# A fused two-layer kernel: the Mamba stage gets its own prologue, a new order at the turn of a round, and four more sums on VectorE

**Profile.** How to read it: one execution, slowest core, us unless ns; L and a number is a source line. 1 busy time by engine, 2 the same in 40 slices (tenths; PEclk the granted TensorE clock), 3 DMA queues, 4 the chain that set the end, 5 groups by cost and what they waited for, 6 DMA issues and landing times. The chain is left out here.

```text
span 2615.8 us, 17465 instructions
## 1 busy us (share of the span) xinstructions
PE 2300.1 (88%) x5384; PEld 987.8 (38%) x5412; DVE 1651.6 (63%) x1991; ACT 779.9 (30%) x1161; POOL 1243.2 (48%) x544
## 2 busy tenths in 40 slices
PE   6895599898998998989888986979999998888998
PEld 2332234333333433433333432433444443343443
DVE  2276767867777786686687778653449999732000
ACT  1343333343253333343334332311330000301211
POOL 0189867767766775875776889710000000500000
PEclk8797789989988989998997998989999999989999
DMA  4133232232222223322222333201000000675321
GB/s 172 62 118 118 93 103 89 83 95 89 96 77 96 90 81 102 88 90 98 86 84 81 91 96 103 84 4 37 4 0 0 0 0 0 241 267 209 115 81 56
DMA packets 104149, 227.50 MB, mean 87 GB/s; under 512 B 14258, under 2 KB 25322, under 8 KB 97156
## 3 DMA queue, kind: packets, MB, share of 16 engines
q1 hardware_dynamic: 99220, 200.30, 23.9%
q10 hardware_dynamic: 2304, 16.78, 1.6%
q0 software_dynamic: 2544, 9.44, 0.9%
HBM read 201.83 MB, written 24.64 MB: 87 GB/s over the span
## 5 line engine op out<-in xcount | busy, mean ns | idle before, releaser
L332 POOL TENSOR_TENSOR h<-h,c_row 128x1024 f32<-128x1024 f32 x256 | 608.4, 2376 | 294.3 <-DVE h L805 280.2
L326 POOL TENSOR_TENSOR h<-du,b_row 128x1024 f32<-128x1024 f32 x256 | 603.1, 2356 | 188.7 <-DVE du L798 92.0
L805 DVE TENSOR_TENSOR_SCAN h<-ps,h 128x512 f32<-128x512 f32 x512 | 609.1, 1211 | 81.3 <-POOL h L326 49.1
L358 ACT ACTIVATE ps<-delta,a_neg 128x512 f32<-128x512 f32 x512 | 349.0, 689 | 471.6 <-DVE h L805 471.3
L495 PE MATMUL ps<-h,ident 128*128 128x512 f32 x768 | 419.4, 678 | 59.7 <-POOL h L332 35.8
L495 PE MATMUL ps<-m_act,down_w 128*128 128x512 f32 x512 | 248.0, 608 | 15.2 <-DVE m_act L837 15.1
L495 PEld LDWEIGHTS ps<-h,ident 128*128 128x128 f32 x768 | 156.5, 211 | 268.8 <-issue 192.2
L495 PE MATMUL ps<-mx,up_w 128*128 128x512 f32 x512 | 242.8, 596 | 11.6 <-DVE m_act L830 11.6
L1524 POOL MEMSET base_f<- 128x128 f32 x1 | 0.2, 204 | 518.9 <-POOLq L1061 518.9
L830 DVE SCALAR_TENSOR_TENSOR m_act<-m_act,ps 128x512 f32<-128x512 f32 x160 | 108.9, 680 | 196.8 <-ACT m_act L455 196.8
L455 ACT ACTIVATE m_act<-ps 128x512 f32<-128x512 f32 x160 | 95.5, 597 | 295.0 <-PE ps L495 295.0
(11 more groups left out here) (198 smaller groups left out, 2755.7 us busy)
## 6 DMA issues: line engine op xcount, KB each, us to landing
b_row<-bc_dram SPq DMA_DIRECT2D x256, 256.0 KB, 3.2
c_row<-bc_dram SPq DMA_DIRECT2D x256, 256.0 KB, 3.1
tw<-in_tw_dram SPq DMA_DIRECT2D x16, 1024.0 KB, 13.1
own_w<-mixed ACTq DMA_DIRECT2D x16, 1024.0 KB, 7.8
tw<-own_w SPq DMA_DIRECT2D x16, 1024.0 KB, 7.2
x_in<-in_x_dram SPq DMA_DIRECT2D x15, 1024.0 KB, 5.1
out_dram<-x_in POOLq DMA_DIRECT2D x8, 512.0 KB, 7.5
part_w<-base_part POOLq DMA_DIRECT2D x6, 512.0 KB, 6.6
```

What stands on the lines that cost most here:

```text
L326: nc.gpsimd.tensor_tensor(h[:, k % TILES], du[:, 2 * half:2 * half + 2, :], spread_over(b_row[:, k % 2, :], 2), ALU.mult)\
L332: nc.gpsimd.tensor_tensor(h[:, k % TILES], h[:, k % TILES], spread_over(c_row[:, k % 2, :], 2), ALU.mult)\
L358: A.activation(ps[:, 2 + i, :], delta[:, r % 2, c, :], ACT.Exp, scale=a_neg[:, c, n:n + 1]).then_inc(scan_scalar.sem, 1)
L805: V.tensor_tensor_scan(v, ps[:, 2 + i, :], v, 0.0, ALU.mult, ALU.add).then_inc(scan_vector.sem, 1)
```

**Timings so far.**

- time, median of 3 runs: 2610.65 us (2604.53 to 2618.46)
- the profiled execution: its own time, its span: 2617.82 us, 2615.8 us
- TensorE busy: 2300.1 us (88%)
- VectorE busy: 1651.6 us (63%)
- GpSimd busy: 1243.2 us (48%)
- ScalarE busy: 779.9 us (30%)
- mean granted TensorE clock: 0.919 of full speed

**Computes.**

```python
h = einsum('bhid,oi,od->bho', x, weighted_sum, weight)        # token mix
h = h + mamba(layernorm(h))
h = h + moe(layernorm(h))                                     # 4 shared parts + 16 experts
h = h + attention(layernorm(h))
h = h + modulated_ffn(layernorm(h))

def mamba(x):
    xz = x @ W_in;  x_in, z = split(xz)
    u = silu(conv(x_in) + conv_b)                             # 4 taps, per channel
    dt_lr, Bm, Cm = split(u @ W_xproj)
    delta = softplus(dt_lr @ W_dt + b_dt)
    dA = exp(delta * -exp(A_log))                             # 512 channels, 16 states
    h_t = dA_t * h_{t-1} + delta_t * u_t * Bm_t               # scan over 512 tokens
    y = sum_n(h * Cm) + D_skip * u
    return (y * silu(z)) @ W_out
```

**Modification.**

`prep` for image 0 gets an order and banks of its own: four banks for the x projections, four for the step-size product, which is made once there instead of twice. The first half of image 1's token mix is written behind the x projections, the second half behind the z projections; its mean, variance and scaling go into the first three steps of round 0, and in round 0 all other preparation comes four steps later (`FIRST_SHIFT`). The second half of x for image 1 is loaded into the state tiles, as that of image 0. Small constants are loaded and made ready earlier, and TensorE gets five products on a zeroed tile at the start.

In the rounds, the first x projection of image r+2 is written in front of the last expert product and the output projection of round r. The second step-size product takes one chunk in each of steps 10 to 13, and VectorE's step sizes steps 11 to 14 (before: two chunks in each of steps 11 and 12). The token mix of steps 11 and 12 and the norm behind it come one step later, the loads of x too, and the experts begin at step 15 and not 14, with one more pair in one step. The sums of steps 22 to 25 go to VectorE, which then has 12 of 32.

```diff
-ON_VECTOR = (14, 15) + tuple(range(26, KSTEP))
+ON_VECTOR = (14, 15) + tuple(range(22, KSTEP))
...
-    X_BANKS, Z_BANKS = (4, 6, 7, 4), (6, 7, 6, 7)
-
-    moe_at = [14 + j - (j >= 7) - (j >= 13) for j in range(MOE)] + [KSTEP, KSTEP + 1]
+    FIRST_SHIFT = 4
+
+    def x_bank(n, c):
+        return (4, 6, 7, 4)[c] if n else 4 + c
+
+    def z_bank(n, c):
+        return (6, 7, 6, 7)[c] if n else 2 + c % 2
+
+    def dt_bank(n, c):
+        return (4, 6, 4, 4)[c] if n else (5, 6, 7, 4)[c]
+
+    def tok_bank(n):
+        return 0 if n == 1 else 6
+
+    moe_at = [15 + j - (j >= 4) - (j >= 7) - (j >= 13) for j in range(MOE)] + [KSTEP, KSTEP + 1]
...
# SyncE, loads
-                if hi and b:
-                    sp.wait_ge(norm_tensor.sem, norm_tensor.at(b, "tok_lo"))
+                if hi and b == 1:
+                    sp.wait_ge(norm_tensor.sem, norm_tensor.at(0, "tok"))
+                elif hi and b or b == 1 or b == 2:
+                    sp.wait_ge(norm_tensor.sem, norm_tensor.at(b - 1 + hi, "tok_lo"))
...
-                dst = x_first_hi if hi and b == 0 else x_in[:]
+                dst = x_first_hi if hi and b < 2 else x_in[:]
...
-                    if k == 11 and r + 2 < B:
+                    late = 0 if r else FIRST_SHIFT
+                    if k == 12 + late and r + 2 < B:
                         load_x(r + 2, 1)
-                    if k == 16 and r + 3 < B:
+                    if k == 17 + late and r + 3 < B:
                         load_x(r + 3, 0)
...
# GpSimd, first input tile
+                elif k == 0:
+                    pool.wait_ge(norm_tensor.sem, norm_tensor.at(1, "tok"))
...
# TensorE
                 if k == 9:
-                    if n:
+                    if n >= 2:
                         pe.wait_ge(prep_vector.sem, prep_vector.at(n - 1, "zg3"))
+                        pe.wait_ge(prep_scalar.sem, prep_scalar.at(n - 1, "abs1"))
...
-                if k == 11:
+                if k == 12:
                     pe.wait_ge(x_loaded[1], n * 16 + 16)
                     tokens(1, 0, half // 2)
-                if k == 12:
+                if k == 13:
                     tokens(1, half // 2, half).then_inc(norm_tensor.sem, 1)
...
+                if n == 0:
+                    pe.wait_ge(norm_vector.sem, norm_vector.at(0, "xn"))
+                    for c in range(DC):
+                        project_in(x_bank(0, c), c)
+                    norm(1, 9)
+                    project_in(z_bank(0, 0), DC)
+                    project_in(z_bank(0, 1), DC + 1)
+                    columns()
+                    after_scalar("xd")
+                    for c in range(DC):
+                        step(c, dt_bank(0, c))
+                    after_vector("zg0")
+                    project_in(z_bank(0, 2), DC + 2)
+                    after_vector("zg1")
+                    project_in(z_bank(0, 3), DC + 3)
+                    norm(1, 12)
+                    norm(1, 13)
+                    return
...
                 if k == 8:
+                    after_vector("zg2")
+                    step(1, dt_bank(n, 1))
                     after_scalar("abs0")
-                    step(1)
-                    after_scalar("abs1")
-                    step(2)
+                    step(2, dt_bank(n, 2))
                 if k == 9:
                     after_scalar("abs2")
-                    step(3)
-                if k == 11:
+                    step(3, dt_bank(n, 3))
+                if k == 10:
                     after_scalar("abs3")
-                    step(0)
-                    after_vector("delta0")
-                    step(1)
-                if k == 12:
-                    after_vector("delta1")
-                    step(2)
-                    after_vector("delta2")
-                    step(3)
+                    step(0, 4)
+                if 11 <= k <= 13:
+                    after_vector(f"delta{k - 11}")
+                    step(k - 10, 4)
...
+            pe.wait_ge(setup_vector.sem, setup_vector.at(0, "warm"))
+            for w in range(5):
+                mm(ps[:, w % 2, :], xc[:, 0, 0:P], xc[:, 1, :], True, True)
...
                 for k in range(KSTEP + 1):
-                    if r + 1 < B:
-                        prep(r + 1, k)
+                    if r == 0 and k < 3:
+                        norm(1, 14 + k)
+                    if r + 1 < B and (k or r == 0):
+                        prep(r + 1, k - late)
                     if r + 2 < B:
-                        norm(r + 2, k)
+                        norm(r + 2, k - late)
...
                     if k and k - 1 not in ON_VECTOR:
                         sum_states(r, k - 1)
+                if r + 2 < B:
+                    prep(r + 2, 0)
                 if r:
                     expert_step(r - 1, MOE + 1)
+                else:
+                    pe.wait_ge(experts_loaded, EXPERT_LOADS)
                 project(r)
...
# VectorE
-                if k == 11:
-                    step_size(0)
-                    step_size(1)
-                if k == 12:
-                    step_size(2)
-                    step_size(3)
+                if 11 <= k <= 14:
+                    step_size(k - 11)
```

More of the change, by code:

```diff
@@ L35, with __init__ @@
 class Steps:
-    def __init__(self, sem, names):
+    def __init__(self, sem, names, first=None):
         self.sem = sem
         self.names = list(names)
+        self.first = list(first or names)
         self.index = {n: k + 1 for k, n in enumerate(self.names)}
-        assert len(self.index) == len(self.names)
+        self.first_index = {n: k + 1 for k, n in enumerate(self.first)}
+        assert len(self.index) == len(self.names) and len(self.first_index) == len(self.first)
     def at(self, rnd, name):
-        return rnd * len(self.names) + self.index[name]
+        if self.first == self.names:
+            return rnd * len(self.names) + self.index[name]
+        if rnd == 0:
+            return self.first_index[name]
+        return len(self.first) + (rnd - 1) * len(self.names) + self.index[name]
 def tok_cols(b):
@@ L248, in _ @@
             load_x(0, 0)
+            for dst, src in (
+                (taps[:], a["taps"]), (tap_b[:], a["tap_b"]), (d_skip[:], a["d_skip"]),
+                (a_neg[:], a["a_log"]), (lower[:], a["lower"]), (picks_f[:], a["picks"]),
+            ):
+                sp.dma_start(dst, src).then_inc(small_loaded, 16)
             load_x(0, 1)
@@ L306, in _ @@
                             sp.dma_start(dst, a[name].rearrange("(c p) o -> p c o", p=P)).then_inc(proj_loaded, 16)
-                    if k == 14 and r + 1 < B:
+                    if k == 14 + late and r + 1 < B:
                         store_rows(r + 1)
@@ L386, in u_gate, with columns, softplus_exp, softplus_ln @@
                     after_vector(f"conv{c}_{TAPS - 1}")
-                    A.activation(ps[:, X_BANKS[c], :], u[:, q, c, :], ACT.Tanh).then_inc(prep_scalar.sem, 1)
+                    A.activation(ps[:, x_bank(n, c), :], u[:, q, c, :], ACT.Tanh).then_inc(prep_scalar.sem, 1)
                 def z_gate(c):
                     after_tensor(f"z{c}")
-                    A.activation(zg[:, q, c, :], ps[:, Z_BANKS[c], :], ACT.Tanh, scale=0.5).then_inc(prep_scalar.sem, 1)
+                    A.activation(zg[:, q, c, :], ps[:, z_bank(n, c), :], ACT.Tanh, scale=0.5).then_inc(prep_scalar.sem, 1)
                 def magnitude(c):
                     after_tensor(f"dt{c}")
-                    A.activation(delta[:, q, c, :], ps[:, 4, :], ACT.Abs).then_inc(prep_scalar.sem, 1)
+                    A.activation(delta[:, q, c, :], ps[:, dt_bank(n, c), :], ACT.Abs).then_inc(prep_scalar.sem, 1)
+                def columns():
+                    after_tensor("xd")
+                    A.activation(xd[0:XD, :], ps[0:XD, 4, :], ACT.Copy).then_inc(prep_scalar.sem, 1)
+                def softplus_exp():
+                    for pair in range(2):
+                        v = delta[:, q, 2 * pair:2 * pair + 2, :]
+                        act.wait_ge(prep_scalar.sem, prep_scalar.at(n, f"abs{2 * pair + 1}"))
+                        A.activation(v, v, ACT.Exp, scale=-1.0).then_inc(prep_scalar.sem, 1)
+                def softplus_ln():
+                    for pair in range(2):
+                        v = delta[:, q, 2 * pair:2 * pair + 2, :]
+                        act.wait_ge(prep_scalar.sem, prep_scalar.at(n, f"exp{pair}"))
+                        A.activation(v, v, ACT.Ln, bias=1.0).then_inc(prep_scalar.sem, 1)
+                if n == 0:
+                    first_tap(0)
+                    first_tap(1)
+                    u_gate(0)
+                    first_tap(2)
+                    u_gate(1)
+                    first_tap(3)
+                    u_gate(2)
+                    z_gate(0)
+                    u_gate(3)
+                    z_gate(1)
+                    columns()
+                    for c in range(DC):
+                        magnitude(c)
```

(73 more changed lines are left out.)

74 lines of the change are left out of this document (40 added, 34 removed).

**Estimate beforehand.** The prediction saw a single chain before the first scan, three stalls in each round of about 204 us, and TensorE nearly full. Gains of 32, 30, 42 and 21 us sum to 125, less 15 for overlap: 2500 us, range 2455 to 2550.

**After the run.** Change in run time: -5.5%.

The changed kernel takes 2465.35 us (median of 4 runs, 2457.97 to 2469.22) against 2607.59 us (the kernel before, now the median of four runs): a ratio of 0.9449, 95% interval 0.9406 to 0.9493. The profiled span falls from 2615.8 to 2463.9 us, by 151.9 us.

What follows compares the result with a forecast made beforehand.

Steps and rivals of the forecast that it cites:

- The prologue: Before the first scan: own banks per chunk, no second product there and normalisation moved into the scan gain 32 us.
- a little more: Before the end of the first step sizes' logarithms: earlier constants and four separate banks add a small, unsized gain.
- The turn of a round: Between rounds, VectorE idles 8.2 us for a convolution input; projecting x first saves 5 us in six rounds: 30.
- The middle: Mid-round waits, VectorE 12.0 us and GpSimd 9.7: the new order frees 7 us, 42 over six rounds.
- The sums: Beside the experts, moving four sums off TensorE leaves about 3 us a round, 21 in seven rounds.
- The overlap: Whole kernel: 15 us taken off the summed gains because they overlap, as TensorE is nearly full.
- The rival: Scan steps: TensorE waits for four step sizes, delaying sums; rounds grow 8 us, 2635 us; chance of slower 0.03.

**Why the prediction was right, and which terms were off.**

**The forecast and the main cause.** The forecast was 2500 us, between 2455 and 2550, from a sum of 125 us gained less 15 us for overlap; measured were 2465.35 us against 2607.59, 142 us gained. The cause has two parts. The first scan starts 45.8 us earlier (77.2 us, not 123.0), and rounds 1 to 6 together are 106.8 us shorter (1144.6 us, not 1251.4), some 18 us each. The earlier scan is the new prologue's: with that alone and the rounds of the kernel before, the first scan came at 78.4 us. The shorter rounds come from three edits that were undone one at a time: with four sums put back on TensorE rounds 1 to 6 took 62.4 us more, with the x projection behind the output projection again 46.1, with the old order of the middle (step-size products two to a step, token mix and x loads a step earlier) 10.6. That is 119.1 us; undone together, with the experts' old steps, they cost 118.7.

Not all of this is the order of the work. TensorE falls to half clock (1.2 of 2.4 GHz) for some 17 us in steps 8 to 11 of some rounds and not of others; in the changed kernel a round with that stretch took 200.3 us, one without 191.2. Between rounds alike in this, the sums are worth 4.5 us, the x projection 6.9 to 7.0 and the middle 3.2, and in the last two cases this includes 3.4 to 10.3 us more at half clock that came with the undone edit. A round of the kernel before and one of the changed kernel with the same 30.7 us at half clock differ by 8.7 to 10.7 us (209.0 and 211.0 against 200.3). So 9 to 15 of the 18 us a round belong to the edits at a like clock, and the rest goes with less time at half clock, 120.3 and not 217.9 us in the six rounds. The runs do not divide it further.

**Luck in the sum.** For the three parts of a round the prediction added 30, 42 and 21 us, 93 in all. Edit by edit, between rounds alike in the stretch, they are 42 (six times 7.0), 19 (six times 3.2) and 32 (seven times 4.5), again 93: the middle's excess made up for what the other two lacked. That their sum came out is luck, and each term has to be judged by itself.

**The prologue: mechanism right, term too small.** The forecast was 32 us. The part that was worked out, from the end of the logarithms to the first scan, was right: 31 expected, 32.2 measured (37.6 to 5.4 us). What was put down as "a little more" was 13.7 us: the logarithms themselves end at 71.75 us and not 85.41. Following the chain in the two traces, the token products end 3.8 us earlier, from there to the scaled image 3.7 us are saved, from there to the copied columns of the x projection 1.9 us, and from there through four separate banks to the end of the logarithms 4.2 us. Without the five products on zeros that open the changed kernel the first token products took 1.8 us longer and the time was the same (2463.57 us), so the clock of these first products is a small part of it. Round 0 did not pay the work back: 158.6 us, and 160.0 before.

**The turn of a round: right, somewhat small.** Five us a round were expected for writing the first x projection in front of the output projection, since TensorE's second projection still follows it. With the x projection put back behind the output projection the kernel took 2509.39 us, VectorE's convolution waited 8.08 us again, and a round was 6.9 to 7.0 us longer. The projection moved into time in which TensorE stood waiting, and the output projection ran in 7.13 us rather than 8.83. With the old order rounds 2 to 6 had 3.4 to 9.4 us at half clock in their first three steps, with the new one none; the forecast did not count that.

**The middle: right waits, term more than double the truth.** Seven us a round were expected from VectorE's wait for step-size products (12.0 us) and GpSimd's wait for a row of B behind an x load (9.7 us). With the whole middle put back both waits returned (10.1 and 8.9 us), and a round grew by 3.2 us only. The step that failed is the worth put on these waits. VectorE's longest, 6.1 us, lies inside GpSimd's 8.9 us, so the two are one hole and not two. And the new order does not close it: both engines still stand there for 4.4 us, behind sixteen token products that keep TensorE busy for 7.1 us. The prediction had named the token products as what stays, and left them too little. A comparison of the two kernels' traces alone misleads here: steps 8 to 14 fell by 11.2 us, but only 5.1 of them came back with the middle's order, and 4.5 came back with the sums, which stand elsewhere, in rounds that got the half-clock stretch.

**The sums: right cause, term small.** Three us a round were expected from moving four sums off TensorE, held down by GpSimd's pace. Between rounds with the same time at half clock it was 4.5, and with the sums put back the kernel took 2519.56 us, 54 us more, the most of the three edits of a round. With the sums left on VectorE and products by a zero weight in their place on TensorE it took 2510.60 us, and steps 20 to 31 were 70.4 us as with the sums put back (66.0 in the changed kernel, all three in rounds with the half-clock stretch). So TensorE's own time sets these steps, not the freeing of the tiles. A round's 4.5 us make some 30 us over seven rounds; the rest of the 54 us goes with the clock, since rounds 2 to 5 with the sums put back each carried a half-clock stretch that cost the changed kernel 9.1 us in the one round that had it. Why the stretch came more often then was not shown.

**The overlap: a deduction without a ground.** Fifteen us were taken off because TensorE is nearly full. The three edits of a round cost as much undone together as one by one (118.7 and 119.1 us), so no overlap shows. The deduction and the prologue's 14 us make up 29 of the 32 us by which the gain was underestimated (110 forecast, 142 measured).

**The rival: not seen.** It was feared that TensorE, waiting in order for a VectorE step size in each of four steps, would hold back the sums. In a middle round TensorE does wait for a step size, once for 2.2 us (before: twice, 1.7 us together). But GpSimd's waits for TensorE in front of its input tiles were 7.2 us in a whole round before and are 7.4 now, and the longest of these, 4.4 us, stands behind the token products and not behind a step size; with the old middle put back they were 3.0 us, beside 8.9 for the row of B.

**What to carry to other kernels.**

Read the stretch in which an engine has almost no idle time (here TensorE beside the experts: 68.63 of 70.4 us) before the one with the longest waits: of the 6.0 us of TensorE time taken from it here, 4.4 came off the stretch, while two engines' waits that lie at the same time are counted once, and something else may still stand behind them. In a loop over rounds, compare rounds with the same time at the lower clock, step by step, before an edit is given credit for a difference, and count waits over one whole round, from its start to the next. Work that can run early belongs in an engine's gap in front of a long block, as the x projection at the turn.

**What the runs showed of the hardware.**

Two neighbouring rounds of the changed kernel ran the same instructions on TensorE at the same distances from the round's start (the 135 in the first 52 us within 0.2 us) and were granted different clocks. These are 2 us and the following 17 us of round 5, then the same places of round 4:

```profile
1050.40:1052.40 2.00, 2.00 (x13) 1.52 (x13) 2.00 (x1) 1.21 (x3) 1.14 (x1) 1.00 0.44 126
1052.40:1069.40 17.00, 17.00 (x20) 5.38 (x19) 10.89 (x20) 8.30 (x11) 9.30 (x4) 0.50 0.14 46
859.20:861.20 2.00, 2.00 (x12) 1.50 (x13) 2.00 (x1) 1.16 (x3) 1.08 (x1) 1.00 0.34 112
861.20:878.20 17.00, 17.00 (x38) 6.32 (x36) 11.31 (x25) 11.93 (x15) 11.74 (x6) 1.00 0.35 109
```

Round 5 fell to 1.2 GHz, 20 instructions of TensorE lie in those 17 us, and the round took 9.1 us more; round 4 stayed at 2.4 GHz with 38. In front of the fall TensorE had run a z projection, a step-size product of 17 rows, the gate's products of 16 columns and part of a sum, with no idle time in the profile (whose ends of products are modelled). The Trainium skill ("TensorE: Matmul & The Clock Gate", section "HAM oscillation — how this bites in real kernels") tells of a clock that falls when the engine waits between groups of products; this stretch does not bear it out, as the profile shows no wait in front of it.

Often rounds 2 to 5 of a kernel are all of one length: 204.8, 204.8, 204.8 and 204.7 us with the stretch, when the sums were put back; 215.2 and three times 215.0 us with it, with the prologue alone; four times 191.3 us without it, when the five first products were left out. Not always: with the x projection put back a single round of 207.3 us stands among rounds of 198.1 to 198.4. What decides which pattern a kernel falls into was not tried and stays open.

VectorE's product of two tiles in SBUF for du (128x1024) took from 1.2 to 4.4 us in the changed kernel, 2.84 us in the median; the two that took 1.2 us ran while GpSimd was idle. GpSimd's work beside it does not settle its time alone: in the kernel before two such products took 1.2 us with GpSimd busy for 1.0 us of it.
